# Node stage behind layer one with joined weights and a VectorE score part, last node stage with components in pairs

## The edit

In `nodes_att`, a stage whose two weights together have at most 512 columns, and no biases ("joint": n1 alone), holds both weights in one tile and writes both results of a window to one PSUM bank. The score part is no longer a matmul: VectorE multiplies the rows that ScalarE has put into `stage` with the attention row and sums them, one chunk behind. The store of a chunk waits for it. VectorE's loop is unrolled there. In `nodes_3` two components of 64 channels are transposed together as 128 columns and multiplied with a block-diagonal 128x128 weight, whose zeros GpSimd writes before the blocks are loaded.

```diff
@@ -1435,11 +1435,16 @@
         x_t = one("x_t", [P, KX * CW, P])
         stage = one("stage", [P, CW, table.shape[-1]])
         extra = table.shape[-1] - widths[0]
-        if next_att:
+        joint = w_in is not None and not b_in and sum(widths) <= 512
+        lin = next_att is not None and not joint
+        if lin:
             w_lin = LinearWeights(one, KI, LH, next_att[2])
+        if next_att and joint:
+            low_products = one("low_products", [P, next_att[2]])
         bias_row = one("bias", [P, bias.shape[-1]])
         ones_row = one("ones", [1, P])
-        w_sb = [one(f"w{o}", [P, KI, n]) for o, n in enumerate(widths)] if w_in else [one("w3", [C3, 4, 2, C3])]
+        w_all = one("w_in", [P, KI, sum(widths)]) if w_in else None
+        w_sb = [w_all[:, :, sum(widths[:o]):sum(widths[:o + 1])] for o in range(2)] if w_in else [one("w3", [C3, 4, 2, C3])]
         b_sb = [one(f"b{o}", [1, n]) for o, n in enumerate(widths)] if b_in else []
@@ -1448,12 +1453,13 @@
         ring = ctx.enter_context(nc.psum_tensor(f"{tag}_ring", [P, 3, 512], F32))
         flat = ring[:, :, :].rearrange("p b c -> p (b c)")[:, 0:CW * D].rearrange("p (w c) -> p w c", w=CW)
         weights_in, stored, ready, lin_ready = sem("weights"), sem("stored"), sem("ready"), sem("lin_ready")
-        n_outs = 2 if w_in else 1
+        n_outs = 2 if w_in and not joint else 1
         first = ["y_t", "out"] if w_out is not None else []
-        pe_s = Stages(sem("pe"), first + ["x_t"] + (["lin"] if next_att else []) + project_stages(n_outs))
-        act_s = Stages(sem("act"), first[:1] + (["c_std"] if residual else []) + ["x_t"] + (["lin"] if next_att else []) + project_stages(n_outs))
+        pe_s = Stages(sem("pe"), first + ["x_t"] + (["lin"] if lin else []) + project_stages(n_outs))
+        act_s = Stages(sem("act"), first[:1] + (["c_std"] if residual else []) + ["x_t"] + (["lin"] if lin else []) + project_stages(n_outs))
         dve_s = Stages(sem("dve"), ["taken", "biased"]
                        + (["xr"] + norm_stages("c") + ["kept"] if residual else ["relu"]))
+        lows = Stages(sem("lows"), [f"low{w}" for w in range(CW)])
         block = ctx.enter_context(nc.Block())
         n_in = 1 + (2 if w_in else 8) + len(b_sb) + (w_out is not None)
 
@@ -1474,6 +1480,9 @@
                 load(w_o[:, :, :], w_out.rearrange("(k p) n -> p k n", p=P))
             with sp.Fori(0, CHUNKS) as c:
                 sp.wait_ge(act_s.sem, act_s.at(f"proj{CW - 1}_{n_outs - 1}", c))
+                if next_att and joint:
+                    sp.wait_ge(lows.sem, lows.at(f"low{CW - 1}", c))
+                    settle(sp)
                 sp.dma_start(chunk_rows(table, c), stage[:, :, :]).then_inc(stored, 16)
             sp.wait_ge(stored, 16 * (CHUNKS + 1))
             if extra:
@@ -1522,11 +1531,12 @@
                 mm.then_inc(pe_s.sem, 1)
                 pe.wait_ge(act_s.sem, act_s.at("x_t", c))
                 pe.wait_ge(act_s.sem, act_s.at(f"proj{CW - 1}_{n_outs - 1}", c - 1))
-                if next_att:
+                if lin:
                     project_linear(pe, pe_s, lambda kc, w: x_t[:, kc * CW + w, :], w_lin, KI, LH, turn)
                 if w_in:
                     project(pe, pe_s, act_s, c, lambda kc, w: x_t[:, kc * CW + w, :],
-                            [pieces(w_sb[o], KI, 0, widths[o]) for o in range(2)], [b[:, :] for b in b_sb], ring, ones_row[:, :])
+                            [pieces(w_all, KI, 0, sum(widths))] if joint else [pieces(w_sb[o], KI, 0, widths[o]) for o in range(2)],
+                            [b[:, :] for b in b_sb], ring, ones_row[:, :])
                 else:
                     for w in range(CW):
                         if w >= 3:
@@ -1549,11 +1559,15 @@
                 act.wait_ge(pe_s.sem, pe_s.at("x_t", c))
                 nc.scalar.copy(x_t[0:PX, :, :], turn[0:PX, 0:KX * CW, :]).then_inc(act_s.sem, 1)
                 act.wait_ge(stored, 16 * (c + 1))
-                if next_att:
+                if lin:
                     keep_linear(act, pe_s, act_s, c, turn, stage, widths[0], LH)
                 for w in range(CW):
                     act.wait_ge(pe_s.sem, pe_s.at(f"proj{w}_0", c))
-                    if w_in:
+                    if joint:
+                        nc.scalar.copy(stage[:, w, 0:widths[0]], ring[:, w % 3, 0:widths[0]])
+                        nc.scalar.mul(own[:, bass.ds(c * CW + w, 1), 0:widths[1]].rearrange("p a n -> p (a n)"), ring[:, w % 3, widths[0]:512],
+                                      own_scale).then_inc(act_s.sem, 1)
+                    elif w_in:
                         nc.scalar.copy(stage[:, w, 0:widths[0]], ring[:, (2 * w) % 3, 0:widths[0]]).then_inc(act_s.sem, 1)
                         act.wait_ge(pe_s.sem, pe_s.at(f"proj{w}_1", c))
                         nc.scalar.mul(own[:, bass.ds(c * CW + w, 1), 0:widths[1]].rearrange("p a n -> p (a n)"), ring[:, (2 * w + 1) % 3, 0:widths[1]], own_scale).then_inc(act_s.sem, 1)
@@ -1567,9 +1581,18 @@
         def _(dve):
             dve.sem_inc(dve_s.sem, dve_s.start)
             dve.wait_ge(weights_in, 16 * n_in)
-            if next_att:
+            if lin:
                 linear_weights(dve, w_lin, w_sb[0], *next_att, lin_ready)
-            with dve.Fori(0, CHUNKS) as c:
+            dve.sem_inc(lows.sem, lows.start)
+
+            def low(c):
+                for w in range(CW):
+                    dve.wait_ge(act_s.sem, act_s.at(f"proj{w}_0", c))
+                    dve.wait_ge(lows.sem, lows.at(f"low{w}", c) - 1)
+                    nc.vector.tensor_tensor_reduce(low_products[:, :], stage[:, w, 0:widths[0]], next_att[0][:, :], SLOPE, 0.0, ALU.mult, ALU.add,
+                                                   stage[:, w, widths[0]:widths[0] + 1]).then_inc(lows.sem, 1)
+
+            def chunk_of(c):
                 def link(name, ins):
                     ins.then_inc(dve_s.sem, 1)
@@ -1595,6 +1618,16 @@
                     link("kept", nc.vector.tensor_copy(x, y[:, :, :]))
                 else:
                     link("relu", nc.vector.tensor_scalar(y[:, :, :], y[:, :, :], 0.0, None, ALU.max))
+
+            if next_att and joint:
+                for c in range(CHUNKS):
+                    chunk_of(c)
+                    if c:
+                        low(c - 1)
+                low(CHUNKS - 1)
+            else:
+                with dve.Fori(0, CHUNKS) as c:
+                    chunk_of(c)
 
 
 
@@ -1804,16 +1837,16 @@
         sem = lambda n: ctx.enter_context(nc.semaphore(f"n4_{n}"))
         rows = {n: one(n, [P, C3]) for n in ("gamma0", "beta0", "gamma1")}
         coef = one("coef", [P, 9, C3])
-        w_lin, w_b = one("w_lin", [C3, 4, C3]), one("w_b", [C3, 4, C3])
-        weights_in = sem("weights")
+        w_lin, w_b = one("w_lin", [P, 2, P]), one("w_b", [P, 2, P])
+        weights_in, cleared = sem("weights"), sem("cleared")
 
         with ExitStack() as first:
             tmp = lambda n, s: first.enter_context(nc.sbuf_tensor(f"n4_{n}", s, F32))
-            turned = tmp("turned", [C3, 4 * CW, P])
+            turned = tmp("turned", [P, 2 * CW, P])
             a, b = tmp("a", [P, CW, 4, C3]), tmp("b", [P, CW, 4, C3])
             squares = tmp("squares", [P, CW, 3, C3])
             vv, aa, part, poly0, poly1 = (tmp(n, [P, CW, C3]) for n in ("vv", "aa", "part", "poly0", "poly1"))
-            turn = first.enter_context(nc.psum_tensor("n4_turn", [P, 20, P], F32))
+            turn = first.enter_context(nc.psum_tensor("n4_turn", [P, 12, P], F32))
             ring = first.enter_context(nc.psum_tensor("n4_ring", [P, 1536], F32))
             flat = ring[:, 0:CW * D].rearrange("p (w i c) -> p w i c", w=CW, i=4)
@@ -1829,10 +1862,17 @@
                 for n, of in (("gamma0", m.inputs["L3_gamma0"]), ("beta0", m.inputs["L3_beta0"]), ("gamma1", m.inputs["L3_gamma1"])):
                     load(rows[n][:, :], row_everywhere(of))
                 load(coef[:, :, :].rearrange("p t c -> p (t c)"), row_everywhere(m.inputs["L3_Wc"]))
+                sp.wait_ge(cleared, 2)
                 for i in range(4):
-                    load(w_lin[:, i, :], m.inputs["L3_W_lin1"] if i else m.inputs["L3_W_lin0"])
-                    load(w_b[:, i, :], m.inputs["L3_WB1"] if i else m.inputs["L3_WB0"])
+                    half = slice(i % 2 * C3, (i % 2 + 1) * C3)
+                    load(w_lin[half, i // 2, half], m.inputs["L3_W_lin1"] if i else m.inputs["L3_W_lin0"])
+                    load(w_b[half, i // 2, half], m.inputs["L3_WB1"] if i else m.inputs["L3_WB0"])
                 sp.wait_ge(weights_in, 12 * 16)
+
+            @block.gpsimd
+            def _(pool):
+                for t in (w_lin, w_b):
+                    nc.gpsimd.memset(t[:, :, :], 0.0).then_inc(cleared, 1)
 
             @block.tensor
             def _(pe):
-                                mm = nc.tensor.transpose(turn[0:C3, i * CW + w, :], (b if phase else a)[:, w, i, :], m.ident[:, :])
```

(13 more changed lines are left out.)

## The computation

```python
# layer one, second convolution: heads = 1, ch = 256, x = h of (3125, 512)
xl = (x @ Wl).reshape(n, heads, ch)
xr = (x @ Wr).reshape(n, heads, ch)
g = xl[src] + xr[dst]
e = jnp.einsum('ehc,hc->eh', jax.nn.leaky_relu(g, NEG), att)
# leaky_relu(g) = 0.2 g + 0.8 relu(g): the kernel keeps 0.2 * (xl . att) of each
# node beside its row, as one more column of the table that the edges gather.
...
# layer three: msg0 is (n, 64), msg1 (n, 64, 3): four components of 64 channels
A0 = msg0 @ W_lin0
A1 = jnp.einsum('ncx,cd->ndx', msg1, W_lin1)
vv = jnp.sum(A1 * A1, -1)
B0 = Wc0[:, 0] * A0 + Wc0[:, 1] * A0 * A0 + Wc0[:, 2] * vv + Wc0[:, 3] * A0 ** 3 + Wc0[:, 4] * A0 * vv
B1 = (Wc1[:, 0] + Wc1[:, 1] * A0 + Wc1[:, 2] * A0 * A0 + Wc1[:, 3] * vv)[..., None] * A1
o0 = B0 @ WB0 + sc0
o1 = jnp.einsum('ncx,cd->ndx', B1, WB1) + sc1
```

## The kernel as it stood

| | before |
|---|---|
| time, median of 3 runs | 7352.24 us (7350.9 to 7373.84) |
| time of the profiled execution | 7358.37 us |
| its span | 7356.5 us |
| TensorE matmul busy | 5136.9 us (70%) |
| VectorE busy | 4453.0 us (61%) |
| ScalarE busy | 2409.4 us (33%) |
| stage n1, first transposes to last copy out | 3647.7 to 3812.6 us |
| granted clock in n1: lin of the second chunk (3687 to 3695) | 0.56 |
| granted clock in n1: its projection (3695 to 3715) | 0.92 |
| `nodes_3`, first part | 7034 to 7270 us |
| granted clock there (7049 to 7270) | 0.55 |

### Its profile

One profiled execution on the slowest core, in us unless ns is written; L12 is line 12 of the kernel. 1 busy time (PEld: TensorE's weight loads), 2 busy tenths in 40 slices (PEclk: granted clock), 3 DMA queues, 4 the chain that ended last, 5 costly groups with the idle time before them and its releaser, 6 DMA issues. The chain is left out here.

```text
span 7356.5 us, 107864 instructions
## 1 busy us (share of the span) xinstructions
PE 5136.9 (70%) x18711; PEld 3368.8 (46%) x18712; DVE 4453.0 (61%) x9899; ACT 2409.4 (33%) x6344; POOL 3534.2 (48%) x3439
## 2 busy tenths in 40 slices
PE   6876866665554777776876665857664668888864
PEld 4764755554332222222465543424442445555553
DVE  5563532222225999996616665539996548888834
ACT  1321310000112888884426663211000123333320
POOL 0027747777772555555517772027770035555500
PEclk9999998887767999997978887878997879999965
DMA  0211334442002666664418885238883212222200
GB/s 28 82 60 38 83 101 129 129 129 63 24 24 74 169 171 170 171 169 119 113 43 140 138 141 98 67 89 245 244 239 85 54 51 73 72 72 73 71 16 18
DMA packets 680073, 749.38 MB, mean 102 GB/s; under 512 B 346927, under 2 KB 498280, under 8 KB 679761
## 3 DMA queue, kind: packets, MB, share of 16 engines
q0 software_dynamic: 180544, 463.47, 25.4%
q1 hardware_dynamic: 499477, 285.38, 14.6%
HBM read 649.08 MB, written 95.24 MB: 101 GB/s over the span
## 5 line engine op out<-in xcount | busy, mean ns | idle before, releaser
L814 POOL DMA_INDIRECT a_rows<-source,a_pair x1476 | 1504.0, 1019 | 804.8 <-issue 335.8
L839 PE MATMUL a_sums<-a_rows,ident 128*128 128x256 f32 (+1 forms) x2832 | 1035.7, 512 | 52.1 <-DVE a_rows L939 49.7
L831 PE MATMUL a_near<-own,a_hot_t 128*128 x726 | 341.4, 555 | 711.8 <-DVE a_hot_t L887 711.3
L839 PEld LDWEIGHTS a_sums<-a_rows,ident 128*128 128x128 f32 x2832 | 606.6, 221 | 471.0 <-issue 163.9
L1682 POOL DMA_INDIRECT e_rows<-table_up,e_idx x532 | 579.3, 1089 | 472.0 <-DMA e_rbf<-in_rbf_t 327.5
L869 ACT ACTIVATE a_rows<-a_rows,a_power 128x128 f32<-128x128 f32 (+1 forms) x2420 | 785.2, 409 | 7.9
L895 DVE TENSOR_TENSOR a_mixed<-a_rows,a_near 128x1024 f32<-128x1024 f32 (+1 forms) x360 | 568.4, 1579 | 198.4 <-DMA a_rows<-source,a_pair 180.8
L352 POOL DMA_INDIRECT e_rows<-in_x,e_idx x532 | 518.5, 975 | 161.9 <-issue 152.5
L657 POOL DMA_INDIRECT by_dst_slots<-by_dst_pairs,by_dst_place x440 | 467.6, 1063 | 153.0 <-issue 139.8
L831 PEld LDWEIGHTS a_near<-own,a_hot_t 128*128 128x128 f32 x726 | 121.2, 207 | 912.9 <-issue 910.9
L366 PE MATMUL e_sums<-e_rows,e_hot 128*128 128x256 f32 x1056 | 361.0, 502 | 242.9 <-DMA e_rows<-in_x,e_idx 222.1
(11 more groups left out here) (509 smaller groups left out, 10563.5 us busy)
## 6 DMA issues: line engine op xcount, KB each, us to landing
a1v_part<-parts SPq DMA_DIRECT2D x125, 256.0 KB, 2.7
parts<-a_part SPq DMA_DIRECT2D x120, 256.0 KB, 2.4
parts<-a_part SPq DMA_DIRECT2D x234, 128.0 KB, 3.7
sd_key_r<-by_dst_key_cols SPq DMA_DIRECT2D x110, 256.0 KB, 3.1
sr_key_r<-by_row_key_cols SPq DMA_DIRECT2D x104, 256.0 KB
a_rows<-source,a_pair POOLq DMA_INDIRECT x1476, 4.8
e_attr<-in_ea SPq DMA_DIRECT2D x133, 128.0 KB
a_near_r<-by_dst_near_f SPq DMA_DIRECT2D x252, 64.0 KB, 5.1
```

Of the source, the lines that this page charges most:

```text
L814: pool.indirect_dma_start(out=rows[b][:, j, :], out_offset=None, in_=table, in_offset=bass.IndirectOffsetOnAxis(ap=pair[b][:, j, 1:2], axi ...
L831: nc.tensor.matmul(near[b % 2][:, 0:W], hot_t[b % 2][:, 0, :], own[:, bass.ds(w, 1), :].rearrange("p a c -> p (a c)"), start=True, stop=False)
L839: nc.tensor.matmul(sums[b % 2][:, 0:W], m.ident[:, :], rows[b][:, j, V0:V0 + W], start=(j == 0), stop=(j == J - 1)).then_inc(pe_s.sem, 1)
```

## Timing with the edit

The kernel now needs 1.6% less time.

The changed kernel takes 7241.63 us in the median of four runs (7230.69 to 7249.28), beside 7351.57 us before (7347.88 to 7373.84, four runs). The ratio is 0.9841 with a 95% interval of 0.9825 to 0.9857: faster by about 1.6%, by 110 us between the medians and by 105 to 129 us by the interval. The profiled execution took 7249.28 us with a span of 7247.4 us, the slowest of the four.

What follows compares the result with a forecast made beforehand. The two changed stages were taken to run alone on the chip, so chunk gains reach the end five times over: 74 + 33 + 1 = 108 us, and 7352 - 108 = 7244 us, between 7226 and 7264.

Steps and rivals of the forecast that it cites:

- the terms of the two changed stages: Last node stage: 74 us over 10 phases; node stage behind layer one: 33 us in five chunks, plus 1 us.
- In the last node stage a chunk is one chain through TensorE, ScalarE and VectorE: Last node stage: each chunk is one chain, so its gain arrives at the end five times; 7.4 us per phase.
- Half as many transposes and half the copy: Last node stage: halved transposes give back about 2.1 us and the halved copy 1.05 us in each of 10 phases.
- Half as many matmuls at an unchanged price: Last node stage: 128 output columns cost no more than 64, so halved matmuls give back 4.3 us per phase.
- TensorE sets the pace in the node stage behind layer one: Node stage behind layer one: TensorE bounds each chunk, with 7.9 us of score part before 19.2 us of projection.
- the score part leaves the path whole: Node stage behind layer one: all 7.9 us per chunk leave the path, since VectorE idles during the projection.
- Joining the two weights into one tile is worth nothing: Node stage behind layer one: joined weights keep the column count, so nothing was counted for them.
- The projection would pay for the slow stretch: Node stage behind layer one: projection moves into the low-clock stretch, charged 1 to 2 us per chunk, leaving 6.5 net.
- the weight sums ahead of the first chunk: Node stage behind layer one: VectorE's weight sums ahead of the first chunk go, giving 2 us.
- the score part and store behind the last matmul: Node stage behind layer one: the last chunk's score part and store come 1 us later.
- The way to the other side: Both stages: paired instructions cost twice, copies gain 10 us, low-clock projection loses 35; about 7377 us, chance of slower 0.01.

## Afterwards

### Why the prediction was right in its sum, and where its steps missed

The forecast was 7244 us and 108 us of gain; 7241.6 us and 110 us were measured. That it came within 2 us is luck: the terms of the two changed stages were too small by 10 and 7 us (34 forecast and 44 measured, 74 and 81), and the unchanged stages, for which nothing was charged, were 16 us longer in the trace.

The main cause of the outcome is that TensorE issues fewer narrow instructions, whose price doesn't fall with their width: 0.22 us each at the low clock with 1 as with 64 columns. It acts in both places. In the last node stage, pairs alone (`nodes_3` changed and nothing else) brought the kernel to 7277.1 us from 7358.5 us on the same chip, the stage from 227.8 us to 149.1. With paired transposes and copies but four narrow matmuls per window the stage took 199.3 us, with the full change 146.9: of its 81 us, 52 come with the matmuls and 28 with transposes and copies. Of the 52 the lower count is worth about 41 at the low clock; the other 11 are groups and transposes that ran at the high clock once the matmuls were wide. In the node stage behind layer one, moving only the score part to VectorE took the stage from 186.0 us to 141.6, joining only the weights left it at 185.1.

**In the last node stage a chunk is one chain through TensorE, ScalarE and VectorE, so what a step gives back arrives at the end.** Right. TensorE, ScalarE and VectorE still alternate, the VectorE steps are as long as before (13.27 us of idle on TensorE before the second transposes, as before), and what the other two gave back arrived at the end.

**Half as many transposes and half the copy give back 2.1 and 1.05 us in each of ten phases (a phase is transposes, copy, matmuls, twice in each of five chunks).** Right: summed over the ten groups, transposes fell from 41.6 to 20.3 us (21.3 us; forecast 21), and TensorE's idle behind each copy from 2.4 to 1.4 us (10.6 us; forecast 10.5).

**Half as many matmuls at an unchanged price give back 4.3 us in each phase.** The mechanism was right. Forty instructions of 64 columns took 8.2 to 8.8 us before; twenty of 128 columns took 4.0 to 4.6 us at the low clock. That the operands now fill 128 partitions and not 64 cost next to nothing: 0.23 us per instruction against 0.22 before. The Trainium skill, in "TensorE: Matmul & The Clock Gate", section "LDWEIGHTS (loading the stationary operand)", says that a weight load is timed by its columns and not by its rows; the traces agree: at the low clock twenty loads of 128 rows by 128 columns took 4.34 us after the change and forty of 64 rows by 128 columns 8.61 us before, 0.22 us each. The size was off: 48.4 us in ten groups (85.5 us down to 37.1), where 43 were forecast. Four of the ten groups ran at the high clock, 2.49 to 2.57 us in place of 4.3 to 4.6. I had priced everything there at 1.2 GHz, the level of nearly the whole stage before. With ScalarE's copy made twice, so that TensorE idled 2.5 us and not 1.4 ahead of them, three of these four groups were slow again at 4.1 us. With paired transposes and four narrow matmuls per window nine of the ten groups stayed at the low clock throughout.

**TensorE sets the pace in the node stage behind layer one, and the score part leaves the path whole.** Right, and larger than forecast. The five groups of one-column matmuls were 8.7, 7.9, 8.7, 7.8 and 8.6 us long, 41.7 us; the forecast took the second, 7.9, for all five.

**Joining the two weights into one tile is worth nothing.** Right within a microsecond: 185.1 us against 186.0 with the weights joined alone, and 141.6 against 141.7 with them apart beside the VectorE score part. Columns set the price of wide instructions: 80 of 256 columns took 19.21 us, 40 of 512 took 19.12.

**The projection would pay for the slow stretch that the thin matmuls had filled, 1 to 2 us per chunk.** Wrong, and the step that failed. The clock did drop in the gap of 2.46 us between transposes and projection, and the projection did begin at the low clock. But it had paid for that before as well, behind 8 us of thin matmuls. The two kernels by stretches, the first chunk of before (the one-column matmuls, then the projection):

```profile
3653.80:3662.40 8.60, 8.54 (x40) 8.54 (x41) 2.18 (x2) 0.00 (x0) 7.08 (x6) 0.51 0.02 3
3662.40:3682.40 20.00, 20.00 (x83) 17.20 (x83) 0.00 (x0) 3.56 (x10) 15.12 (x17) 0.87 0.02 1
```

the start of the second chunk's projection before:

```profile
3694.90:3699.30 4.40, 4.40 (x14) 3.64 (x14) 0.00 (x0) 0.54 (x2) 0.00 (x0) 0.62 0.00 0
```

and the first chunk of after (the start of the projection, then the rest):

```profile
3656.10:3660.50 4.40, 4.35 (x6) 1.84 (x7) 2.04 (x2) 0.00 (x0) 3.79 (x3) 0.61 0.01 0
3660.50:3675.00 14.50, 14.50 (x35) 6.41 (x34) 1.78 (x8) 2.64 (x8) 10.88 (x12) 1.00 0.02 1
```

Thin matmuls, busy throughout, stood at 0.51 for 8.6 us, and the projection behind them had a mean of 0.87, the low level in part. Without them the clock is back within the first 4.4 us of the projection, with a mean of 0.61 there. The second chunk of before began just so behind its thin matmuls: 0.62 for 4.4 us, then 1.00. The five projections took 98.7 us before and 95.6 us after: 3 us back, where 6.5 us were charged (5 x 7.9 = 39.5 us for the one-column matmuls, of which 33 were left). The stage gave 44 us and not 33 plus 1: 41.7 for the one-column matmuls, 3.1 for the projections, 1.9 for the weight sums ahead of the first chunk, less 0.7 for the slower first transposes (4.41 us against 3.74) and 0.8 for the score part and store behind the last matmul, 45 in all.

**What the sum left out: the rest of the kernel.** Stages whose work did not change took 16 us more in the profile after than in the one before. In part their lengths vary from profile to profile, whatever the change. The node stage ahead of the last edge stage took 177.5 us before, 185.0 after, 185.6 with the weights joined alone, 178.3 with the whole change to the stage behind layer one and nothing else. One group of it shows how. The same 20 instructions, second chunk, before:

```profile
5829.77 4.58 PE L1510 MATMUL n_ring<-n_w_o,n_y_t 128*128 128x256 f32 x20 [1.40 <-ACT n_y_t L1546]
```

and after:

```profile
5791.35 7.37 PE L1519 MATMUL n_ring<-n_w_o,n_y_t 128*128 128x256 f32 x20 [1.39 <-ACT n_y_t L1556]
```

In the profile before, this group took 4.58 us in two of five chunks and 6.8 to 6.9 in the others; in the profile after it took 7.3 to 7.4 in all five. The Trainium skill, in "TensorE: Matmul & The Clock Gate", section "Part 1: The HAM clock gate (the "warmup" mystery)", states that how many matmuls run slow before the clock rises differs between runs of one kernel; no two runs of the same kernel were profiled here, but the stage with the same code stood at 177.1, 177.5, 178.3, 179.2, 184.9, 184.9, 185.0 and 185.6 us in eight profiles, each of another kernel.

Whether the change itself costs the other stages some microseconds stays open, and the traces lean towards it. Everything but the two changed stages summed to 6942.7, 6944.1 and 6945.9 us in three profiles with the score part on TensorE (before, pairs alone, weights joined alone), and to 6951.0, 6955.6 and 6958.8 us in three that moved it (the changed stage behind layer one alone, the score part with weights apart, the full change). Two more that moved it, with narrow matmuls and with the copy made twice, gave 6969.5 and 6977.8 us, but at a time when before itself took 7377.78 us in a single run and the attention of the second convolution took 872 us and not 851 to 860. Without that attention stage the three stand at 6082 to 6092 us and the five at 6097 to 6106. A gap between the two sets is more than I would expect of scatter alone, though that stage was left out with the numbers in view; and no run shows where such a cost would come from, while the node stage ahead of the last edge stage, at 177.1 us in one of the five and 185.6 in one of the three, doesn't follow it. The times of the parts alone, 81 and 41 us, add up to 122 us beside the 110 us of both (105 to 129 by the interval of the ratio), so they don't settle it either.

**The range and the rival.** 7226 to 7264 us held all four runs. The way to the other side needed paired instructions at twice the price and the whole projection at the low clock, 34 us; the paired ones cost what narrow ones do (0.23 us against 0.22), and the projection took 19.1 us.

### What to carry to other kernels

Price a narrow TensorE instruction by its count, not by its columns: at the low clock 40 float32 instructions took 8.5 to 8.8 us, whether they had 1, 64 or 128 output columns, while 80 of 256 columns took as long as 40 of 512. So pack thin products (two 64-channel blocks into one block-diagonal 128) or move a one-column product to an engine that idles there; merging two products of 256 columns brings nothing.

Compare a change by the lengths of its own stages as well as by the total. A sum that comes out right to 2 us can hold a stage term that is 10 us too small and unchanged stages that moved by 16.

### What the runs showed of the hardware that was not expected

With less than half of TensorE's work left in the last node stage, its clock was higher: the mean granted clock of the stage's stretch went from 0.56 to 0.64, though TensorE's busy time there fell from 126.8 to 56.5 us. These are the rows by stretches, before, after, and with paired transposes and copies but four narrow matmuls per window:

```profile
7034.00:7262.00 228.00, 126.78 (x600) 115.93 (x600) 63.36 (x105) 34.93 (x21) 0.13 (x1) 0.56 0.01 2
```

```profile
7006.00:7152.00 146.00, 56.54 (x300) 52.13 (x300) 62.70 (x105) 24.28 (x20) 0.55 (x2) 0.64 0.02 4
```

```profile
7017.60:7216.80 199.20, 108.77 (x500) 103.84 (x500) 63.38 (x105) 24.26 (x20) 0.54 (x2) 0.52 0.01 3
```

TensorE could be busy for longer with narrow instructions and not reach the high clock: one-column matmuls stood at 0.51 through 8.6 us without a pause, 64-column ones at 0.50 through 8.8 us, while behind 4.0 to 4.6 us of 128-column ones the ten transposes already took 1.26 to 1.80 us in place of 2.37. It is no strict rule: the second chunk's one-column matmuls had a mean of 0.56, and one of the ten 64-column groups had 0.65 and took 6.91 us. What in the instructions makes the difference was not measured apart.
